# Row maxima one chunk further ahead, start transfers in another order, and the last projection in quarters

**Profile.** One profiled execution on the slowest core, in us unless ns is written; L12 is line 12 of the kernel. 1 busy time (PEld: TensorE's weight loads), 2 busy tenths in 40 slices (PEclk: granted clock), 3 DMA queues, 4 the chain that ended last, 5 costly groups with the idle time before them and its releaser, 6 DMA issues.

```text
span 1901.8 us, 81213 instructions
## 1 busy us (share of the span) xinstructions
PE 1731.2 (91%) x36352; PEld 1101.8 (58%) x36352; DVE 1304.8 (69%) x2256; ACT 1186.8 (62%) x2162; POOL 489.8 (26%) x599
## 2 busy tenths in 40 slices
PE   6589988989989998999989999899998999999996
PEld 4155555555655655656556566656655565765663
DVE  5567776857758676777748677586775867677752
ACT  1066665767657675666746667566764766666783
POOL 2131112303413043221523114131342304311040
PEclk8689999999999999999999999999999999999998
DMA  7546327343363425454363542626336351434200
GB/s 253 112 125 161 97 76 140 82 121 102 97 126 98 125 81 101 122 132 117 88 108 91 139 109 78 136 68 153 98 93 128 82 140 53 112 92 107 64 4 12
DMA packets 162914, 200.91 MB, mean 106 GB/s; under 512 B 44046, under 2 KB 120238, under 8 KB 162310
## 3 DMA queue, kind: packets, MB, share of 16 engines
q1 hardware_dynamic: 161205, 191.30, 41.1%
q10 hardware_dynamic: 1168, 4.22, 0.6%
q0 software_dynamic: 192, 0.20, 0.0%
HBM read 147.44 MB, written 48.20 MB: 103 GB/s over the span
## 4 chain that ended last, share of the span: by engine, by line
PE 62%; DVE 13%; SPq 6%; POOL 5%; issue 5%; DMA 5%; ACT 2%; another core or an unknown queue 0%; POOLq 0%; ACTq 0%
PE p_misc L1318 21%; PE p_sc L1318 13%; PE p_acc L1371 13%; PE p_mx L1318 13%; DVE maxes L1053 8%; SPq L559 2%; SPq L489 2%; DMA scr_k<-parts 2%; POOL parts L735 2%; DVE rest L1143 2%; POOL g_t L759 1%; DMA scr_ones<-max_parts 1%; POOL z L756 1%; DMA scr_max<-max_rows 1%; POOL parts L733 1%
## 5 line engine op out<-in xcount | busy, mean ns | idle before, releaser
L936 ACT ACTIVATE prob<-p_sc 128x512 f32<-128x512 f32 (+1 forms) x1664 | 960.4, 598 | 509.4 <-PE p_sc L1318 477.4
L1053 DVE TENSOR_REDUCE maxes<-p_mx 128x1 f32<-128x802 f32 x1024 | 985.6, 984 | 408.1 <-PE p_mx L1318 391.7
L1318 PE MATMUL p_sc<-qst,kst 100*32 100x256 bf16 x13056 | 728.4, 276 | 18.9 <-DMA qst<-scr_max 14.1
L1318 PE MATMUL p_mx<-kst,qst 97*32 97x401 bf16 x8192 | 587.9, 342 | 49.4 <-DVE maxes L1053 29.7
L1318 PEld LDWEIGHTS p_sc<-qst,kst 100*32 100x32 bf16 x13056 | 416.7, 98 | 283.0 <-ACT prob L936 39.7
L1371 PE MATMUL p_acc<-prob,vals 128*17 128x256 f32 x6656 | 561.6, 384 | 4.8 <-issue 4.5
L1371 PEld LDWEIGHTS p_acc<-prob,vals 128*17 128x17 f32 x6656 | 214.6, 98 | 185.6 <-issue 68.0
L1318 PEld LDWEIGHTS p_mx<-kst,qst 97*32 97x32 bf16 x8192 | 249.3, 97 | 98.1 <-DVE maxes L1053 68.3
L735 POOL TENSOR_TENSOR parts<-rest,parts 128x512 bf16<-128x512 f32 (+1 forms) x139 | 136.1, 980 | 234.9 <-DVE parts L1145 219.1
L768 POOL TENSOR_TENSOR o_pair<-o_tr,o_rec 128x128 f32<-128x128 f32 x64 | 25.7, 402 | 453.9 <-DVE o_rec L1082 453.3
L1318 PE MATMUL p_misc<-ctxt,w 128*32 128x512 f32 (+1 forms) x1056 | 116.3, 518 | 9.2 <-DVE max_rows L1131 6.2
(11 more groups left out here) (137 smaller groups left out, 1023.2 us busy)
## 6 DMA issues: line engine op xcount, KB each, us to landing
kst<-scr_k SPq DMA_DIRECT2D x384, 200.1 KB
scr_k<-parts SPq DMA_DIRECT2D x94, 384.0 KB, 3.7
ctxt<-in_ctx_turned_dram SPq DMA_DIRECT2D x36, 384.0 KB, 5.2
ctxn<-in_ctx_dram SPq DMA_DIRECT2D x32, 384.0 KB
qst<-scr_q SPq DMA_DIRECT2D x378, 32.0 KB, 2.9
ctxn<-in_ctx_turned_dram SPq DMA_DIRECT2D x28, 384.0 KB
scr_q<-parts SPq DMA_DIRECT2D x15, 384.0 KB, 2.9
g_t<-scr_rstd SPq DMA_DIRECT2D x7, 800.5 KB, 4.9
```

Source lines behind the costliest of these rows:

```text
L936: act.activation(prob[0:rows, u % 2, 2 * half:2 * half + 2, :].rearrange("p h t -> p (h t)"), p_sc[0:rows, half, :], ACT.Exp).then_inc(exp ...
L1053: dve.tensor_reduce(maxes[:, c:c + 1], p_mx[:, c % 2, :, 0:CW], AX.XY, ALU.max).then_inc(chunk_done, 1)
L1318: ins = mm(into[r0:r1, :], weights[:, r0:r1], moving, start=start, stop=stop)
```

**Old kernel.**

| what | before |
|---|---|
| median of 3 runs, us | 1903.46 (1900.06 to 1905.67) |
| profiled execution: time, us | 1903.59 |
| profiled execution: span, us | 1901.8 |
| busy: TensorE, VectorE, ScalarE, GpSimd | 91%, 69%, 62%, 26% |
| mean granted TensorE clock | 0.961 |
| TensorE busy of the first 100 us, and clock there | 57.01 us, 0.77 |
| TensorE busy of 400 to 1000 us, and clock there | 558.60 us, 0.98 |
| TensorE busy of the last 52 us, and clock there | 37.06 us, 0.83 |
| DMA from 2.5 to 22.5 us | 362 to 418 GB/s |

**Task.**

```python
# layer 0
a = layer_norm(ctx) ; Q, K, V = x @ Wq.T, a @ Wk.T, a @ Wv.T      # 16 heads of 16
x = x + tanh(gate) * (softmax(mask(Q K^T / 4)) V) @ Wo.T
# layer 1
y = layer_norm(x) ; q, k, v = y @ q_w + q_b, ctx @ k_w + k_b, ctx @ v_w + v_b
hidden = x + (softmax(mask(q k^T / 4)) v) @ cproj_w + cproj_b
out = hidden + gelu(layer_norm(hidden) @ fc_w + fc_b) @ proj_w + proj_b
```

**Change tried.** The maxima are 7 chunks ahead and not 6, with the units of two chunks shifted to fit. In the start some loads go out later or from another queue: the turned x goes from SyncE's queue to ScalarE's, the ones are stored ahead of the context and placed after the first queries are out, the weights `wo`, `w1`, `wfc`, `wpj`, the biases and `xin` are loaded after the first pieces of keys, the context of the next batch is loaded after the third piece of keys, and its scaled form after the first maxima have moved. The variance, its root and the moves of the root in the body get units of their own. In block 16 the final projection runs in four quarters, each after its GELU, into two PSUM banks.

```diff
@@ -53,11 +53,11 @@
 
 
 DOUBLES = ({1, 3, 11, 14, 18, 24, 27, 31, 37, 40, 43, 51},
-           {1, 3, 8, 13, 16, 21, 27, 30, 34, 37, 40, 49})
-EARLY = 6
+           {1, 3, 8, 12, 16, 21, 26, 29, 34, 37, 40, 49})
+EARLY = 7
 for doubles in DOUBLES:
-    assert all(sum(n - 5 <= u < n + 8 for u in doubles) == 3 for n in (13, 26, 39))
-    assert sum(u < 8 for u in doubles) == 2 and sum(u >= 47 for u in doubles) == EARLY - 5
+    assert all(sum(n - 6 <= u < n + 7 for u in doubles) == 3 for n in (13, 26, 39))
+    assert sum(u < 7 for u in doubles) == 2 and sum(u >= 46 for u in doubles) == 1
 
 
 
@@ -82,10 +82,10 @@
     2: {5: ("WO", 0), 7: ("WO", 1), 20: ("Q",), **k_at(10, 13, 16, 17, 23, 26, 29, 30),
         **tiles_at("V", 33, 36, 39, 42, 45, 49, 50)},
     3: {4: ("XT",), 5: ("WO", 0), 6: ("WO", 1), 11: ("HT",), 16: ("Q",), **k_at(1, 3, 10, 14, 18, 23, 25, 28),
-        **tiles_at("FC", 13, 20, 27, 33), **tiles_at("V", 7, 30, 36, 38, 49, 51, 31), **tiles_at("PJ", 42, 45)},
+        **tiles_at("FC", 13, 20, 27, 33), **tiles_at("V", 7, 30, 36, 38, 49, 51, 31), **tiles_at("PJ", 42, 46)},
     14: {5: ("WO", 0), 7: ("WO", 1), 17: ("XT",), 20: ("Q",), **k_at(11, 13, 15, 16, 23, 26, 29, 30),
          **tiles_at("V", 33, 36, 39, 42, 45, 49, 50)},
-    15: {5: ("WO", 0), 6: ("WO", 1), 11: ("HT",), **tiles_at("FC", 13, 20, 27, 33), **tiles_at("PJ", 42, 45)},
+    15: {5: ("WO", 0), 6: ("WO", 1), 11: ("HT",), **tiles_at("FC", 13, 20, 27, 33), **tiles_at("PJ", 42, 46)},
     16: dict(enumerate([("WO", 0), ("WO", 1), ("HT",), ("FC", 0), ("FC", 1), ("FC", 2), ("FC", 3),
                         ("PJ", 0), ("PJ", 1)])),
 }
@@ -95,8 +95,10 @@
 CTX_LOAD_AT = 5
 TURNED_LOAD_AT = 26
 SCALED_LOAD_AT = 39
-RSTD_OUT_AT = 40
-RSTD_IN_AT = 47
+VAR_AT = 39
+ROOT_AT = 41
+RSTD_OUT_AT = 43
+RSTD_IN_AT = 48
 CTX_PARTS = 4
 CTX_STEP = 2
 
@@ -496,31 +498,35 @@
 
         @block.sync
         def _(sp):
-            sp.dma_start(y[:, :, :], x_turned[0]).then_inc(xt_in, 16)
-            sp.wait_ge(const_made, 1)
+            sp.wait_ge(const_made, 2)
+            sp.dma_start(scr_ones, early_ones[:, :, :].rearrange("p k a -> p (k a)")).then_inc(ones_out, 16)
             for k in range(CTX_PARTS + 1):
                 ctx_load(sp, 0, k)
             for k in range(CTX_PARTS + 1):
                 js = turned_part(k)
                 sp.dma_start(ctxt[:, js, :, :], ctx_turned[0, :, js, :, :]).then_inc(turned_in, 16)
-            with nc.allow_non_contiguous_dma(reason="rows of ones, once"):
+
+            def load_the_rest():
+
                 sp.dma_start(xin[0][:, :, :], x[0].rearrange("(p t) d -> p t d", t=TT)).then_inc(x_in, 16)
-
-                sp.wait_ge(const_made, 2)
-                sp.dma_start(scr_ones, early_ones[:, :, :].rearrange("p k a -> p (k a)")).then_inc(ones_out, 16)
+                sp.dma_start(wo[:, :, :, :], w_out).then_inc(loaded, 16)
+                sp.dma_start(pj_bias[:, :], pj_b.unsqueeze(0).broadcast_to([P, D])).then_inc(loaded, 16)
+                sp.dma_start(tgate, gate.unsqueeze(0).broadcast_to([P, 1])).then_inc(loaded, 16)
+                sp.dma_start(hid[:, 0, :], o_b.unsqueeze(0).broadcast_to([P, D])).then_inc(loaded, 16)
+
+            def place_ones():
+
                 sp.wait_ge(ones_out, 16)
                 ones = scr_ones.rearrange("p a -> (p a)")
                 sp.dma_start(kst[RA:RB, :, :], ones[0:S].unsqueeze(0).unsqueeze(0).broadcast_to([RB - RA, H, S])
                              ).then_inc(ones_in, 16)
                 sp.dma_start(qst[RP:RA, :, :], ones[0:T].unsqueeze(0).unsqueeze(0).broadcast_to([1, H, T])
                              ).then_inc(ones_in, 16)
-            sp.dma_start(pj_bias[:, :], pj_b.unsqueeze(0).broadcast_to([P, D])).then_inc(loaded, 16)
-            sp.dma_start(tgate, gate.unsqueeze(0).broadcast_to([P, 1])).then_inc(loaded, 16)
-            sp.dma_start(hid[:, 0, :], o_b.unsqueeze(0).broadcast_to([P, D])).then_inc(loaded, 16)
-            sp.wait_ge(mask_made, 1)
-            sp.dma_start(scr_mask, mask_h).then_inc(mask_stored, 16)
-
-            sp.wait_ge(mask_stored, 16)
+
+            def store_mask():
+
+                sp.wait_ge(mask_made, 1)
+                sp.dma_start(scr_mask, mask_h).then_inc(mask_stored, 16)
 
             def split_out(blk, piece):
 
@@ -543,6 +549,8 @@
                         for k in (2 * m, 2 * m + 1):
                             hold(sp, k_in[k], 112 * (blk.n + 1))
                     w = chunk_cols(c)
+                    if first and piece == ("K", 0, 0):
+                        hold(sp, mask_stored, 16)
                     sp.dma_start(scr_k[m].rearrange("k r s -> r k s")[:, :, 512 * c:512 * c + w],
                                  ps[:, :, 0:w]).then_inc(parts_out[buf], 16)
 
@@ -634,6 +642,11 @@
                         sp.dma_start(xin[1][:, :, :], x[blk.prep_b].rearrange("(p t) d -> p t d", t=TT)
                                      ).then_inc(x_in, 16)
                     if blk.n0 < 0 and kind == "Q":
+                        place_ones()
+                        store_mask()
+                    if blk.n0 < 0 and piece == ("K", 0, 0):
+                        load_the_rest()
+                    if blk.n0 < 0 and piece == ("K", 0, 2):
                         hold(sp, ctx_stats, 1)
                         for k in range(CTX_PARTS + 1):
                             ctx_load(sp, 1, k)
@@ -668,11 +681,11 @@
                         fetch_keys(n + 1, blk, 1, blk.prep_b, True)
                         fetch_queries(sp, blk, 1)
                         store_rstd(1)
-                        for k in range(CTX_PARTS + 1):
-                            load_scaled(1, k)
                     if blk.n0 < 0 and piece == ("MX", NG):
                         hold(sp, parts_out[0], 16 * blk.uses_through(8, 0))
                         spread_rstd(1)
+                        for k in range(CTX_PARTS + 1):
+                            load_scaled(1, k)
                         fetch_keys(n + 1, blk, 2, blk.prep_b, True)
                         fetch_queries(sp, blk, 2)
 
@@ -797,7 +810,7 @@
                     piece = blk.at.get(u)
                     if blk.n0 < 0 and u == -1:
                         inverse_root(mv[:, :, 1], rstd[:, :], 0, ctx_var, ctx_eps, ctx_rstd)
-                    if loads_ctx(blk) and u == max(STATS_AT) + 2:
+                    if loads_ctx(blk) and u == ROOT_AT:
                         inverse_root(mv[:, :, 1], rstd[:, :], next_prep_b(blk), ctx_var, ctx_eps, ctx_rstd)
                     if blk.post == 0 and u == 10:
 
@@ -837,16 +850,12 @@
 
         @block.scalar
         def _(act):
+            act.dma_start(y[:, :, :], x_turned[0]).then_inc(xt_in, 16)
             act.dma_start(wq[0], wq0).then_inc(wq_in, 16)
             act.dma_start(cols[:, 0:26], vectors).then_inc(vectors_in, 16)
             act.dma_start(wk[0], wk0).then_inc(wkv_in, 16)
             act.dma_start(wv[0], wv0).then_inc(wkv_in, 16)
             act.dma_start(mask_u, mask).then_inc(mask_in, 16)
-            act.dma_start(wo[:, :, :, :], w_out).then_inc(loaded, 16)
-            act.dma_start(w1[:, :, :, :], wqkv1).then_inc(loaded, 16)
-            act.dma_start(wfc[:, :, :], w_fc).then_inc(loaded, 16)
-            act.dma_start(wpj[:, :, :], w_pj).then_inc(loaded, 16)
-
             def save_piece(blk, piece):
                 kind, m, res = piece[0], blk.misc(piece), bank(blk, piece)
                 act.wait_ge(misc_ready, m + 1)
@@ -961,6 +970,10 @@
                             square(blk, k)
                     if piece and piece[0] not in ("MX", "WO", "PJ", "S", "C"):
                         save_piece(blk, piece)
+                    if blk.n0 < 0 and piece == ("K", 0, 1):
+                        act.dma_start(w1[:, :, :, :], wqkv1).then_inc(loaded, 16)
+                        act.dma_start(wfc[:, :, :], w_fc).then_inc(loaded, 16)
+                        act.dma_start(wpj[:, :, :], w_pj).then_inc(loaded, 16)
                     if blk.n0 < 0 and piece == FIRST_VALUES_AFTER:
                         for k in range(NT // 2 + 1):
                             act.wait_ge(first_values, k + 1)
@@ -1213,7 +1226,7 @@
                         divide(blk.group(u // NT) - 1, (u // NT - 1) % NG, (u % NT + 1) // 2)
                     if loads_ctx(blk) and u in STATS_AT:
                         ctx_stat_tiles(blk, tile_pair(STATS_AT[u]))
-                    if loads_ctx(blk) and u == max(STATS_AT) + 1:
+                    if loads_ctx(blk) and u == VAR_AT:
                         ctx_var_all(next_prep_b(blk))
                     if blk.post == 1 and (u == 9 if blk.attends else piece == ("HT",)):
                         ln_apply(1, hid, blk.post_b)
@@ -1457,6 +1470,18 @@
                     return
                 ins.then_inc(misc_ready, 1)
 
+            def last_projection(blk):
+
+                pe.wait_ge(misc_saved, blk.misc(("FC", 2)) + 1)
+                for k in range(FT // 2):
```

(14 more changed lines are left out.)

**Effect.** Change in run time: -3.1%.

The changed kernel takes 1841.49 us, the median of four runs (1839.99 to 1849.38), against 1903.05 us before in the same rounds: a ratio of 0.9685, with a 95% interval of 0.9654 to 0.9716. It is 61.6 us faster, about twice the 31.5 us that were forecast. The profiled execution took 1849.38 us, with a span of 1847.6 us. It is the longest of the four, so the two profiles differ by 54.2 us only.

What follows compares the result with a forecast made beforehand. The prediction took TensorE, busy for most of the time in the attention blocks, and its stops as what counts: 1903.5 us less 20 (body), 6 (start) and 5.5 (end), 31.5 in all, gives 1872 us, between 1862 and 1889.

Steps and rivals of the forecast that it cites:

- The chunk ahead: Attention blocks: nearly all 26.5 us of transpose stops go, but the waits for chunk maxima grow; 20 us counted.
- the sum: Whole kernel: 20 us in the body, 6 us at the start and 5.5 us at the end, 31.5 us together.
- The change acts in three places: Whole kernel: gains only in the body (20 us), the start (6 us) and the end (5.5 us).
- The start: Start: ones stored first, late weights put off, scaled context moved behind the store of the maxima; 6 us gained.
- most of what the context gains is given back: Start: context arrives 3 to 4 us earlier, mostly given back as late weights move with the first keys.
- the forecast's own way to the other side: Maxima waits grow by 26.5 us, first keys held back 9 us, end saves 5.5 us: 1907 us; slower had chance 0.03.
- 4 us for moving the scaled context away: Start: 1.66 MB of scaled context go behind the store of the maxima, worth about 4 us at 400 GB/s.
- The end: Final projection in quarters begins when the fully connected layer ends, ending near 1892.6 instead of 1898.8; 5.5 us counted.

**Why the prediction was wrong.**

The direction was right, and the size was half of what came: 31.5 us were forecast, 61.6 us measured. The main cause of the measured outcome is the body, the attention blocks between the start and the end of the kernel. With the changes of the body alone the kernel took 0.9693 of its time before, 3.6 us more than with the whole change. The gain of the body has two parts, each shown by undoing it in the changed kernel: with the maxima six chunks ahead again, and the units of two chunks as before, it lost 36 us, and with the variance, its root and the root's moves back in their old units it lost 20 us. With 7.3 us saved at the end and 3.8 us lost in the start this makes 59.5 us of the 61.6.

**The chunk ahead: the right mechanism, priced too low.** The forecast took the 26.5 us in which the transposes of the maxima wait for VectorE and counted 20 us, since VectorE was thought to use these pauses. The waits did go (2.6 us are left), and TensorE's wait for the chunk maxima did not grow (29.7 us before, 29.2 us after). A wait was also counted at its length, and it costs more: with six chunks ahead again 22.0 us of these waits came back, and the kernel lost 36 us. Part of the difference is TensorE's clock. By the granted clock it was at 1.2 GHz for 78.5 us of the body before, for 51.2 us with six chunks ahead in the changed kernel, and for 41.0 and 27.3 us in two profiles of the change. In the two kernels with six chunks, seven of thirty falls came within 1 us after a transpose had waited 1.3 us; after the change no transpose in the body waited for the split for more than 0.4 us. What the lower clock costs shows in the third of the four groups of heads in block 2, where about the same matmuls took 27.40 us at a mean clock of 0.89 before and 25.42 us at 1.00 after. In the profiled executions 16.7 of the 52.3 us that the body lost were matmuls that ran faster. The Trainium skill says in "TensorE: Matmul & The Clock Gate", section "Part 1: The HAM clock gate (the "warmup" mystery)", that the clock is set by how busy the array has been; these numbers agree.

**The moves of the root: a term that the sum did not have.** The failing step is "The change acts in three places", by which the forecast meant the chunk ahead, the start and the end. There was a fourth. The new units for the variance, its root and the store of the root stand in the diff, and the forecast gave them no price; undone, they cost 20 us. In the kernel before, GpSimd's root (2.44 us) stood ahead of the last GELU, for which the projection on TensorE then waited 1.8 us in each of five odd blocks, and the store of the root, 1601 single values, stood ahead of the fetch of the next keys. The last groups of the six odd blocks that do this took 225.2 us before and 196.7 us after; they came back to 214.8 us with these units undone, and stayed at 194.2 us with only the chunks undone. The waits for the GELU (9.1 us) and the stops for which the profile names no releaser but "issue" (29.4 us in the body) stood among the waits of the kernel before, and the forecast gave neither a price. The first went to nothing; of the second 20.9 us are left, and why they came is open in part. What such a stop does to the clock shows in block 7 before: behind a stop of 3.38 us sixteen matmuls took 2.09 us that had taken 1.07 us ahead of it.

**The start: the sign was wrong.** 6 us were forecast, and the new start costs 3.8 us (129.8 us to the copy of the first group's sums, against 126.0 us with the old start in the same rounds; over all profiles 127.1 to 132.6 us in six with the new start, 127.1 and 126.0 us in two with the old one). The forecast said that most of what the context gains is given back, and that was too mild: the late weights and the next context moved with the first keys, whose last store took 11.17 us instead of 4.49 us, and the first chunk of the maxima began at 63.5 us instead of 56.7 us. That was the forecast's own way to the other side, first keys 9 us late; 6.8 us came. Behind the maxima it counted 4 us for moving the scaled context away. The store of the maxima took 10.62 us instead of 12.64 us, and TensorE's wait for it fell by 6.2 us, but the next queries then stood behind the scaled context, and TensorE waited 5.0 us for them.

**The end: right.** 5.5 us were forecast, 7.3 us came. The projection ran from the end of the fully connected layer and took 7.16 us, a little less than the 7.6 us of four quarters at the fast pace and far from the 9.71 us of before.

**What to carry to other kernels.**

Price every line of a diff that moves an instruction to another place in an engine's order, not only the one that gives the change its name: look up what stands behind it in that engine's order or queue and who waits for that. Count a stop of TensorE with the matmuls after it, by comparing busy time of the same number of matmuls at either granted clock. When loads are put off, look at what they will meet, and what will stand behind them, at their new time.

**What the runs showed of the hardware.**

TensorE's clock fell to 1.2 GHz behind short stops too: seven times within 1 us after a transpose had waited 1.3 us, in the kernel before and in the one with six chunks ahead again, and the 78.5 us at that clock in the body before became 41.0 and 27.3 us in two profiles of the change.

Stops of TensorE put down to "issue" lie where pieces on the profile's queue 8, of the kind "instruction", come late: pieces of 16 KB, some 6 us apart in the body (the median over the run), have a gap of 11.5 to 19.1 us in each last group of the six odd blocks before. Five of the sixteen largest of these stops end 1.3 to 1.6 us after a piece has landed; the three longest do not. That speaks for late code as the cause of some of them; what made the others is open. With the root stored by rows of 48 bytes instead of single values of 4 bytes the kernel took 0.9630 instead of 0.9685 of its time before, with intervals that touch. These stops came to 15.4 us instead of 20.9 us, but with single values and only the variance and the root moved back they came to 14.0 us, so what the size of the elements does to them is open.
